# Quantised feed-forward stage of a decoder: 16-bit integer steps in place of floats, both products on VectorE

## The edit

Values on the grid are kept as 16-bit integers. ScalarE writes `gate` and `up` as int16 steps (`to_steps`), so that the conversion at its output rounds. The sigmoid reads int16 steps with the scale as its factor. GpSimd multiplies the sigmoid by 2^16 and writes uint16. VectorE multiplies integer steps by integer steps, both for gate x sigmoid and for gate x up; GpSimd's product is gone, and so are VectorE's passes that turned rounded values back, but for the one ahead of the down product, which reads int16. The loop over the 12 halves is written out, with rings of 4 buffers. `scale_of` gets up to two more small multiplications. The rings of the sigmoid go from 6 float tiles to 3 float and 3 integer tiles.

```diff
-SIG_RING = 6
+SIG_RING = 3
+STEP_RING = 4
...
+        def to_steps(to, frm, k):
+            return act.activation(to, frm, ACT.Copy, scale=inv[:, k:k + 1])
...
         def gate_and_up(g):                                  # ScalarE
...
-                    at = gate[:, m, bass.ds(g * GRP, GRP)]
-                    to_integer(at, at, 0).then_inc(f_magic_g, 1)
+                    if positive(g):
+                        act.wait_ge(f_gated, SIG_RING + (g - 1) * FT + m + 1)
+                    to_steps(gate_n[:, m], gate[:, m, bass.ds(g * GRP, GRP)], 0).then_inc(f_magic_g, 1)
                 if tile(g, m, 1):
                     h, n = tile(g, m, 1)
-                    act.wait_ge(f_gate_q, h * FT + n + 1)
-                    act.wait_ge(f_gated, h * FT + n + 1)
+                    act.wait_ge(f_magic_g, h * FT + n + 1)
+                    act.wait_ge(f_sig_q, h * FT + n + 1)
                     act.sem_inc(waited, 1)
-                    act.activation(sig[:, n % SIG_RING, :], gate[:, n, bass.ds(h * GRP, GRP)], ACT.Sigmoid).then_inc(f_sig, 1)
-                if tile(g, m, 2):
-                    h, n = tile(g, m, 2)
-                    at = sig[:, n % SIG_RING, :]
-                    act.wait_ge(f_sig, h * FT + n + 1)
-                    act.activation(at, at, ACT.Identity, bias=magic_col[:], scale=2.0 ** 16).then_inc(f_sig_i, 1)
+                    act.activation(sig[:, n % SIG_RING, :], gate_n[:, n], ACT.Sigmoid,
+                                   scale=scale[:, 0:1]).then_inc(f_sig, 1)
...
-        with act.Fori(0, FT) as m_:
-            for half in range(2):
...
-                to_integer(at, at, 0).then_inc(f_magic2, 1)
...
-                to_integer(at, at, 1).then_inc(f_magic_u, 1)
+        for n in range(2 * FT):
+            m, cols = n // 2, slice(n % 2 * HALF, (n % 2 + 1) * HALF)
+            if n >= STEP_RING:
+                act.wait_ge(f_product, n - STEP_RING + 1)
+            to_steps(gate_steps[:, n % STEP_RING], gate[:, m, cols], 0)
+            to_steps(up_steps[:, n % STEP_RING], up[:, m, cols], 1).then_inc(f_magic_u, 1)
...
         def gate_and_up(g):                                  # VectorE
...
-                    dve.wait_ge(f_magic_g, g * FT + m + 1)
-                    from_integer(at, at, 0).then_inc(f_gate_q, 1)
                     dve.wait_ge(f_kept, F_BANKS + (NG + g) * FT + m + 1)
                     largest(peak[:, 1, bass.ds(g * FT + m, 1)], up[:, m, bass.ds(g * GRP, GRP)])
+                if tile(g, m, 3):
+                    h, n = tile(g, m, 3)
+                    at = bass.ds(h * GRP, GRP)
+                    dve.wait_ge(f_sig_q, SIG_RING + h * FT + n + 1)
+                    dve.scalar_tensor_tensor(out=gate[:, n, at], in0=sig_n[:, n % SIG_RING, :], scalar=gate_step[:],
+                                             in1=gate_n[:, n], op0=ALU.mult, op1=ALU.mult).then_inc(f_gated, 1)
...
-                from_integer(g_at, g_at, 0)
...
-                from_integer(u_at, u_at, 1).then_inc(f_both_q, 1)
...
+        for n in range(2 * FT):
+            m, cols = n // 2, slice(n % 2 * HALF, (n % 2 + 1) * HALF)
+            dve.wait_ge(f_magic_u, n + 1)
+            dve.tensor_tensor(gate[:, m, cols], gate_steps[:, n % STEP_RING], up_steps[:, n % STEP_RING], ALU.mult).then_inc(f_product, 1)
+            if n:
+                product_peak(n - 1)
+        product_peak(2 * FT - 1)
+        scale_of(4, 1, 2 * FT, both_steps)
...
         def product_grid(n, u):                              # VectorE
             dve.wait_ge(f_magic3, n + 1)
-            from_integer(o_stage[u], o_stage[u], 0).then_inc(f_oq, 1)
+            if positive(n - 1):
+                dve.wait_ge(f_down, n - 1)
+            dve.tensor_scalar(o_stage[u], product_n[u][:], scale[:, 0:1], None, ALU.mult).then_inc(f_oq, 1)
...
+        pool.sem_inc(f_sig_q, SIG_RING)
         with pool.Fori(0, NG) as g:                          # GpSimd
             for m in range(FT):
-                at = sig[:, m % SIG_RING, :]
-                wait_apart(f_sig_i, g * FT + m + 1)
-                pool.tensor_scalar(at, at, MAGIC + 2.0 ** 16 - 1, MAGIC, ALU.min, ALU.subtract).then_inc(f_sig_q, 1)
+                wait_apart(f_sig, g * FT + m + 1)
+                wait_apart(f_gated, g * FT + m + 1)
+                pool.tensor_scalar(sig_n[:, m % SIG_RING, :], sig[:, m % SIG_RING, :], 2.0 ** 16, 1.0, ALU.mult,
+                                   ALU.mult).then_inc(f_sig_q, 1)
         overall(3)
-        with pool.Fori(0, FT) as m_:
...
-                wait_apart(f_both_q, m_ * 2 + half + 1)
-                pool.tensor_tensor(g_at, g_at, u_at, ALU.mult).then_inc(f_product, 1)
         overall(4)
```

More of the change, by code:

```diff
@@ L15 @@
 from contextlib import ExitStack
+import math
 import numpy as np
@@ L24 @@
 I32 = mybir.dt.int32
+I16 = mybir.dt.int16
+U16 = mybir.dt.uint16
 ALU = mybir.AluOpType
@@ L350, in build_in @@
         up = sb("up", [P, FT, B * S], F32, here)
+        gate_step, both_steps = sb("gate_step", [P, 1], F32, here), sb("both_steps", [P, 1], F32, here)
     with ExitStack() as here:
@@ L384, in build_in, with shared @@
     life.close()
-    sig = expertT_w[:].rearrange("p c n -> p (c n)")[:, 0:SIG_RING * GRP].rearrange("p (s n) -> p s n", n=GRP)
+    def shared(at, shape, dt):
+        n = math.prod(shape)
+        size = 2 if dt != F32 else 4
+        view = expertT_w[:].rearrange("p c n -> p (c n)")[:, at // 4:(at + n * size) // 4].bitcast(dt)
+        return view.rearrange("p (s n) -> p s n", n=shape[-1])
+    sig = shared(0, (SIG_RING, GRP), F32)
+    sig_n = shared(6 * 1024, (SIG_RING, GRP), U16)
+    gate_n = shared(9 * 1024, (FT, GRP), I16)
+    gate_steps, up_steps = shared(0, (STEP_RING, HALF), I16), shared(8 * 1024, (STEP_RING, HALF), I16)
+    product_n = [shared(3072 * u, (FT, S), I16) for u in range(2)]
     o_stage = [up[:, :, S * n:S * (n + 1)] for n in range(2)]
@@ L423, in build_in @@
     f_made, f_kept, f_magic_g, f_magic_u = sem("f_made"), sem("f_kept"), sem("f_magic_g"), sem("f_magic_u")
-    f_gate_q, f_sig, f_sig_i, f_sig_q, f_gated = (sem(f"f_{n}") for n in ("gate_q", "sig", "sig_i", "sig_q", "gated"))
-    f_magic2, f_both_q, f_product = sem("f_magic2"), sem("f_both_q"), sem("f_product")
+    f_sig, f_sig_q, f_gated = (sem(f"f_{n}") for n in ("sig", "sig_q", "gated"))
+    f_product = sem("f_product")
     f_magic3, f_oq, f_down, f_added = (sem(f"f_{n}") for n in ("magic3", "oq", "down", "added"))
@@ L1076, in gate_and_up @@
                     act.wait_ge(scales, 2)
-                    at = gate[:, m, bass.ds(g * GRP, GRP)]
-                    to_integer(at, at, 0).then_inc(f_magic_g, 1)
+                    if positive(g):
+                        act.wait_ge(f_gated, SIG_RING + (g - 1) * FT + m + 1)
+                    to_steps(gate_n[:, m], gate[:, m, bass.ds(g * GRP, GRP)], 0).then_inc(f_magic_g, 1)
                 if tile(g, m, 1):
                     h, n = tile(g, m, 1)
-                    act.wait_ge(f_gate_q, h * FT + n + 1)
-                    act.wait_ge(f_gated, h * FT + n + 1)
+                    act.wait_ge(f_magic_g, h * FT + n + 1)
+                    act.wait_ge(f_sig_q, h * FT + n + 1)
                     act.sem_inc(waited, 1)
-                    act.activation(sig[:, n % SIG_RING, :], gate[:, n, bass.ds(h * GRP, GRP)], ACT.Sigmoid).then_inc(f_sig, 1)
-                if tile(g, m, 2):
-                    h, n = tile(g, m, 2)
-                    at = sig[:, n % SIG_RING, :]
-                    act.wait_ge(f_sig, h * FT + n + 1)
-                    act.activation(at, at, ACT.Identity, bias=magic_col[:], scale=2.0 ** 16).then_inc(f_sig_i, 1)
+                    act.activation(sig[:, n % SIG_RING, :], gate_n[:, n], ACT.Sigmoid,
+                                   scale=scale[:, 0:1]).then_inc(f_sig, 1)
         groups(act, gate_and_up)
         act.wait_ge(scales, 3)
-        with act.Fori(0, FT) as m_:
-            for half in range(2):
-                cols = slice(half * HALF, (half + 1) * HALF)
-                at = gate[:, bass.ds(m_, 1), cols]
-                to_integer(at, at, 0).then_inc(f_magic2, 1)
-                at = up[:, bass.ds(m_, 1), cols]
-                to_integer(at, at, 1).then_inc(f_magic_u, 1)
+        for n in range(2 * FT):
[4 more added lines that the diff above has]
+            to_steps(up_steps[:, n % STEP_RING], up[:, m, cols], 1).then_inc(f_magic_u, 1)
         def product_grid(first):
@@ L1106, in product_grid @@
                 if positive(n - 1):
-                    act.wait_ge(f_down, n - 1)
-                to_integer(o_stage[u], gate[:, :, bass.ds(n * S, S)], 0).then_inc(f_magic3, 1)
+                    act.wait_ge(f_oq, n - 1)
+                to_steps(product_n[u][:], gate[:, :, bass.ds(n * S, S)], 0).then_inc(f_magic3, 1)
         product_grid(0)
@@ L1334, in attention, with scale_of @@
                 batches(dve, body)
-        def scale_of(n, k, tiles):
+        def scale_of(n, k, tiles, steps=None):
```

(38 more changed lines are left out.)

## What the kernel has to compute

```python
def act_qdq(x):
    qmax = 2.0 ** (ACT_BITS - 1) - 1.0                      # ACT_BITS = 16
    scale = jnp.maximum(jnp.max(jnp.abs(x)) / qmax, 1e-12)  # one scale for the whole tensor
    return jnp.clip(jnp.round(x / scale), -qmax - 1.0, qmax) * scale

def fixed_qdq_u16(x):
    scale = 1.0 / 65536.0
    return jnp.clip(jnp.round(x / scale), 0.0, 65535.0) * scale
...
x = act_qdq(x)
up = act_qdq(x @ lpbq_dequant(w_up).T)
gate = act_qdq(x @ lpbq_dequant(w_gate).T)
sig = fixed_qdq_u16(jax.nn.sigmoid(gate))
gate = act_qdq(gate * sig)
o = act_qdq(gate * up)
return o @ lpbq_dequant(w_down).T
```

## Baseline

| what | us |
|---|---|
| median of 3 runs | 1329.92 |
| the profiled execution, its own time | 1326.34 |
| its span | 1324.6 |
| scale 2 to scale 3 (L1345 to L1345) | 710.21 to 779.32 |
| scale 3 to scale 4 (L1345 to L1345) | 779.32 to 834.64 |
| down product on TensorE (L799) | 837.61 to 881.43 |

### One profiled run, no edit

How to read it: one execution, slowest core, us unless ns; L and a number is a source line. 1 busy time by engine, 2 the same in 40 slices (tenths; PEclk the granted TensorE clock), 3 DMA queues, 4 the chain that set the end, 5 groups by cost and what they waited for, 6 DMA issues and landing times.

```text
span 1324.6 us, 25935 instructions
## 1 busy us (share of the span) xinstructions
PE 1064.2 (80%) x8996; PEld 831.3 (63%) x8996; DVE 927.6 (70%) x2235; ACT 702.8 (53%) x1499; POOL 268.7 (20%) x365
## 2 busy tenths in 40 slices
PE   1899999999995799998699600767999996775998
PEld 1788888888874677776444200656777764664886
DVE  4678778778765577877544969355788775886665
ACT  2576576658655255555546963233555554342443
POOL 1000000000000344444001947002333332320000
PEclk9899999999999799999899955787999997996999
DMA  8000000000003000000000000010000001000000
GB/s 317 1 1 1 0 0 0 0 0 0 0 1 113 0 2 2 2 2 2 1 0 0 0 0 0 0 64 1 2 2 2 2 2 64 1 0 0 17 16 32
DMA packets 6226, 21.59 MB, mean 16 GB/s; under 512 B 1408, under 2 KB 3712, under 8 KB 5120
## 3 DMA queue, kind: packets, MB, share of 16 engines
q1 hardware_dynamic: 6144, 20.48, 4.1%
HBM read 18.38 MB, written 2.10 MB: 15 GB/s over the span
## 4 chain that ended last, share of the span: by engine, by line
PE 58%; DVE 21%; ACT 8%; issue 6%; DVEq 2%; POOL 1%; DMA 1%; SPq 0%; POOLq 0%; ACTq 0%
PE bank L483 22%; PE duo L483 7%; PE duo L562 4%; PE duo L672 4%; PE duo L787 3%; PE duo L799 3%; DVE peaks L1356 3%; PE bank L608 2%; DVE rowmax L1280 2%; PE bank L696 2%; ACT hi L1007 2%; PE bank L492 2%; PE bank L787 1%; PE bank L587 1%; DVE q L1365 1%
## 5 line engine op out<-in xcount | busy, mean ns | idle before, releaser
L1356 DVE TENSOR_REDUCE peaks<-duo 128x4 f32<-128x1024 f32 x128 | 155.8, 1217 | 35.6 <-PE duo L672 35.5
L1000 ACT ACTIVATE pT<-duo 128x1024 f32<-128x1024 f32 x128 | 131.1, 1024 | 86.7 <-PE duo L678 81.4
L977 ACT ACTIVATE p<-duo,rowmax 128x128 f32<-128x128 f32 (+1 forms) x256 | 106.0, 424 | 113.5 <-DVE rowmax L1280 113.0
L1755 POOL TENSOR_SCALAR q_shift<-hi,top_rows 128x256 fp32r<-128x256 f32 x64 | 58.8, 919 | 264.1 <-ACT hi L1007 264.1
L799 PE MATMUL duo<-downT_w,up 128*128 128x256 f32 x192 | 43.8, 392 | 84.4 <-DVE up L1348 84.4
L1280 DVE TENSOR_REDUCE rowmax<-duo 128x1 f32<-128x128 f32 (+1 forms) x256 | 78.8, 349 | 45.1 <-PE duo L562 44.7
L672 PE MATMUL duo<-hi,q 32*128 32x256 f32 x512 | 82.2, 334 | 25.1 <-DVE peaks L1356 15.9
L799 PEld LDWEIGHTS duo<-downT_w,up 128*128 128x128 f32 x192 | 37.9, 198 | 90.8 <-DVE up L1348 85.3
L492 PE MATMUL bank<-ident,wide_xn 128*128 128x128 f32 x160 | 31.0, 334 | 74.6 <-DVE wk_lo L1233 27.3
L1007 ACT ACTIVATE hi<-bank 128x512 fp32r<-128x512 f32 x64 | 38.3, 598 | 83.6 <-PE bank L483 83.6
L678 PE MATMUL duo<-q,hi 32*128 32x256 f32 x512 | 80.2, 331 | 1.6 <-DVE q_shift L1374 1.4
(11 more groups left out here) (286 smaller groups left out, 3327.5 us busy)
## 6 DMA issues: line engine op xcount, KB each, us to landing
x<-in_x SPq DMA_DIRECT2D x1, 2048.0 KB, 8.2
ctxT<-in_ctxT SPq DMA_DIRECT2D x1, 2048.0 KB, 8.3
expertT_w<-in_expertT SPq DMA_DIRECT2D x1, 2048.0 KB, 7.7
c_tok<-in_c_tok SPq DMA_DIRECT2D x1, 2048.0 KB, 7.8
out<-y SPq DMA_DIRECT2D x4, 512.0 KB, 2.9
wq<-in_wq SPq DMA_DIRECT2D x1, 1024.0 KB, 10.2
wk<-in_wk SPq DMA_DIRECT2D x1, 1024.0 KB, 12.2
wv<-in_wv SPq DMA_DIRECT2D x1, 1024.0 KB, 14.5
```

The source lines that it names most:

```text
L977: last = act.activation(a.p[:, h % a.p_ring, col:col + nk], bank[SCORES_IN[h]][:, col:col + nk], ACT.Exp, bias=rowmax[:, h, qt:qt + 1], ac ...
L1000: act.activation(a.pT[:, g % 4, :], duo[1][:], ACT.Exp).then_inc(s.exp, 1)
L1356: dve.tensor_reduce(a.peaks[:, g // 2 % 2, g % 2 * 2:g % 2 * 2 + 2, :].rearrange("p i q -> p (i q)"), duo[0][:].rearrange("p (q k) -> p q ...
```

## Measured

New time over old: 0.9701, so faster.

The changed kernel took 1289.99 us (median of 4 runs, 1289.29 to 1291.50), the kernel before in all its runs of that comparison 1330.82 us (4 runs, 1327.59 to 1332.03). The ratio is 0.9701, with a 95% interval of 0.9685 to 0.9717: 40.8 us or 3.0% less. The profiled execution of the changed kernel has a span of 1289.4 us.

What follows compares the result with a forecast made beforehand. The prediction took GpSimd to finish last between scales 2 and 3, and the chain through GpSimd's product to bound scales 3 to 4. It summed 5 + 20 + 3 - 1.4, about 27 us less: 1303 us, range 1295 to 1312.

Steps and rivals of the forecast that it cites:

- Scale 2 to scale 3, forecast 5 us less: Between scale 2 and scale 3, GpSimd finishes last; an earlier start and quicker tiles there save together 5 us.
- The failed step: Between scale 2 and scale 3, the change takes one pass of four from ScalarE and VectorE each, none from GpSimd.
- The two parts of that 5 us: Scale 2 to 3: first sigmoid and GpSimd's start about 2.3 us sooner; tiles at 1.97 us, 24 x 0.12 = 2.8 us less.
- Scale 3 to scale 4, product and peaks, forecast 20 us less: ScalarE's first pass to last peak: 50.7 us becomes 12 x 2.35 plus 2.4, or 30.6 us, saving 20 us.
- GpSimd's reduction for scale 4, forecast 3 us sooner: At scale 4, nearly all the 3.5 us between VectorE's last small reduction and GpSimd's goes, saving 3 us.
- The small costs, forecast 1.4 us: Small multiplications with drains at the scales add 0.9 us; a slower int16 VectorE pass ahead of the down product 0.5.
- The strongest way to a slower kernel: GpSimd between scales 2 and 3: uint16 doubling its tile to 4.2 us adds 50 us, about 1350; slower by over 0.3%: 0.03.
- forecast sum of 26.6 us: Whole kernel: the saving 5 + 20 + 3 - 1.4, given in the prediction as about 27 us.
- 0.5 us of added cost: After scale 4: a slower VectorE pass on int16 ahead of the down product, 0.5 us once, as TensorE bounds what follows.

## Looking back

### Why the prediction was wrong, point by point

The main cause of the miss: the change also swapped the two operations of GpSimd's pass over a sigmoid tile, from min and subtract to mult and mult, and that pass fell from 2.16 to 0.62 us for 128 x 512 values. The prediction read the diff as taking nothing from GpSimd, and so kept GpSimd's slow pass as what bounds the time between scale 2 and scale 3. With min and subtract put back and all else as changed (but for the factor 2^16, left out), the kernel took 1297.8 us (1296.2 to 1300.6), inside the forecast range of 1295 to 1312; with mult and mult it took 1290.0, outside it. That leaves 5.2 us up to the forecast 1303, and they come from smaller terms, told below.

- **Scale 2 to scale 3, forecast 5 us less, measured 12.9 in the two traces (69.1 to 56.3).** The failed step is that the change takes no work from GpSimd. Before, ScalarE made a tile every 2.31 us, and GpSimd, which started 12 us into the stretch, took 2.13 us for each and ended 4.5 us after ScalarE. After, GpSimd cleared its first four tiles in 2.81 us and then waited; VectorE, with three passes in place of four, paced the tiles at 1.85 us. Neither part does it alone. The fast pass in the kernel before shortened the stretch by 3.5 us, since ScalarE kept its 2.31 us; the fewer passes with GpSimd's slow operations shortened it by 6.7 us; both together by 12.9. Even so, the reduction for scale 3 began 5.6 us after GpSimd's last pass, and 1.0 us after VectorE was ready for it.
- **The two parts of that 5 us.** The first sigmoid was to be ready 2.3 us sooner and GpSimd's start to move as far. The sigmoid was (5.05 us after scale 2, then 2.72), but GpSimd's first pass began only 1.3 us sooner (12.1 us after scale 2, then 10.7). The slow pass without VectorE's float passes beside it was to save 2.8 us, at 0.12 us a tile; but the two times that the prediction named for a tile, 2.16 and 1.97 us, differ by 0.19, which makes 4.6 us. With min and subtract put back in the changed kernel, 18 tiles in a row took 34.10 us, where they had taken 38.25, 0.23 us less for each. So for a kernel with the slow pass the 5 us were a little low.
- **Scale 3 to scale 4, product and peaks, forecast 20 us less, measured 20.2** (50.7 to 30.5 from ScalarE's first pass to the last peak). The mechanism held: GpSimd, which started late and slowed VectorE beside it, left the chain, and ScalarE and VectorE took two passes for each of the 12 halves, at 2.08 and 2.26 us (2.35 forecast for either). With only the product moved to VectorE, the stretch between the scales lost 8.2 of its 55.3 us; with the product back on GpSimd in the changed kernel it was 12.6 us longer than the 31.8 of the change. Neither the move nor the integers alone gives the 23.5.
- **GpSimd's reduction for scale 4, forecast 3 us sooner, measured 3.4.** It began 3.5 us after VectorE's last small pass before and 0.1 us after. GpSimd's reduction follows its last ordinary instruction by 5.5 to 6.2 us in every profile here where such an instruction came shortly before it, and with no product on GpSimd the reduction for scale 4 came after 31.5 us of idle time and at once. The Trainium skill says in "GPSIMD Engine Reference", section 2.1, that the first call of a freshly loaded routine costs about 6 us that no instruction of the profile shows. The traces agree in size, but no run shows that the loading of a routine is what the 5.5 to 6.2 us are.
- **The small costs, forecast 1.4 us, were about 0.6.** The two added multiplications at scale 4 took 0.21 us each, 0.28 with the gap behind each, and the pass ahead of the down product did not get slower on int16: 1.02 us for 1536 columns with either type.
- **The strongest way to a slower kernel was 16-bit output doubling GpSimd's pass.** It did not: float32 and uint16 outputs both took 0.62 us with mult and mult. The doubt was placed at the right instruction, with the wrong sign and for the wrong reason: the pair of operations set its time, and not the output type.

Against a forecast sum of 26.6 us, the 40.8 us between the medians are 14.2 more: 7.9 between scale 2 and scale 3, 1.4 between scale 3 and scale 4, 2.2 behind, and 2.8 that no trace places. The two traces place 38.0: 36.3 between scale 2 and scale 4, and 1.7 behind, for which the prediction had only 0.5 us of added cost. Of the 1.7 us, 0.7 lie in the down product on TensorE (43.80 to 43.13 us); what shortened the rest is not shown. As to the 2.8, the part ahead of the change was 2.8 us longer in the changed kernel's profile and not shorter, at a granted clock of 0.54 over 10 us where the profile before had 1.00, and a variant of the kernel before had the long form too. So the time of that part varies with the clock, whatever the change, and why the clock fell in some executions and not in others stays open.

### What to carry to other kernels

In a diff that changes the type of an output, look at what else changes on the same line: here the pair of operations, passed over as a detail, was worth 7.8 us beside the other passes saved, and 3.2 us without them. Where several engines are nearly equally busy, cuts can be worth more together than apart: in this stretch 3.5 and 6.7 us alone, and 12.9 together. Cost each combination. GpSimd's time at a reduction over the partitions was here not the 0.37 us of the reduction but the 5.6 us ahead of it and the 10 us behind it. In this kernel it paid to give GpSimd no other work around one.

### What the runs showed of the hardware

- GpSimd's scalar pass over 128 x 512 float32 values with constants depends on the operations: 0.62 us for mult with mult or mult with add, 1.9 to 2.0 us in the changed kernel for any of the tried pairs with min or subtract (2.1 to 2.2 for min with subtract in the kernel before), 1.66 us in the mean for one mult alone. With mult and mult the output type made no difference (0.62 us to float32 and to uint16).
- After a reduction over partitions, GpSimd's next ordinary instruction began 9.9 to 12.8 us after the reduction ended, though its input was ready about 3 to 5 us after that end.
- Some VectorE passes are slowed by a GpSimd pass beside them. These two ran side by side in the kernel before, and VectorE's pass over 1024 columns took 2.83 us; in the kernel before with no product on GpSimd its mean was 0.744 us. VectorE's peak pass over as many columns kept its 1.2 us beside GpSimd's product. GpSimd's product took 2.51 us beside the slowed pass and 2.36 beside a peak pass:

```profile
801.02 2.51 POOL L1814 TENSOR_TENSOR gate<-gate,up  x1 [0.91 <-DVE up L1348]
804.35 2.36 POOL L1814 TENSOR_TENSOR gate<-gate,up  x1 [0.82 <-DVE up L1348]
...
801.25 2.83 DVE L1348 TENSOR_SCALAR up<-up,scale  x1
804.00 2.33 DVE L1438 TENSOR_REDUCE peak<-gate  x2
```

The Trainium skill says in "GPSIMD Engine Reference", section 8, that GpSimd shares its SBUF interfaces with VectorE and contends with VectorE's two-port modes and its instructions with two inputs in SBUF. This trace agrees for the first, at nearly four times the time, if the pass that was slowed runs in such a mode, which no line of the trace names. For the second it shows no slowing: VectorE's product of gate and sigmoid, with two inputs in SBUF, took 0.68 us in the mean from 737 to 770 us in the kernel before, while GpSimd was busy for 32.79 of 33 us.
- ScalarE wrote int16 as fast as float32: 1.13 us for 1024 columns as a scaled copy to int16, and the same 1.13 us to float32 in the changed kernel with the product on GpSimd. With the constant added and float32 out it took 1.23 us in the kernel before.
